# An adaLN block with attention and a top-2 expert layer: K without its shift, V's weights in halves, experts' rows turned four blocks at a time

### What does this kernel compute?

```python
    sa, ca, ga, sb, cb, gb = (mod[:, 0], mod[:, 1], ..., mod[:, 5])   # mod = silu(c) @ wmod
    ...
    h = _layernorm(x, axis=-1) * (1 + ca) + sa
    x = x + ga * _L0_attn_ref(h, wq, wk, wv, wo)      # 16 heads of 128, 8 K/V heads, softmax over 4096 keys
    h = _layernorm(x, axis=-1) * (1 + cb) + sb
    x = x + gb * _L0_ffn_ref(h, router_w, router_b, expert_w, expert_b, proj_w, proj_b, norm_w)
    ...
    # inside _L0_ffn_ref: 8 experts of 2048 x 2048, the two best of each row
    logits = x @ router_w + router_b
    topk_vals, topk_idx = jax.lax.top_k(logits, 2)
    expert_out = silu(x @ expert_w[e] + expert_b[e])
    combined = sum of the two chosen, weighted by softmax(topk_vals)
    y = x + combined @ proj_w + proj_b
    out = norm_w * y / rms(y)
```

### Which lines change?

K no longer gets its bias: the shift adds the same number to all scores of one query, which the softmax cancels. The 16 loads of the shift's columns go into a buffer of their own (over x's first two tile buffers), start once 20 tiles of x are normalized, and their sums stand at units 35 to 56; x's tile 20 waits for them. V's weights are loaded as two halves of columns. Fewer of the experts' weights are converted in the first stage (40 for 48). Choosing and placing are cut into steps that stand between the output projection's evictions. Turning takes one of the 16 column blocks of four row blocks at a time, so an eviction is one operation of 512 columns; 8 gathered blocks are held instead of 6. The biases' operands cover 128 rows, their second part and the ring's offsets come later.

```diff
-SHIFT_POS = list(range(22, 38))
-KBIAS_POS = 37
+SHIFT_POS = [35 + 7 * k // 5 for k in range(16)]
+SHIFT_READ_POS = 58
-NSTG = 6
+NSTG = 8
+GROUPS = [range(lo, min(lo + 4, E + NOV)) for lo in range(0, E + NOV, 4)]
-NCV_KV = 48
+NCV_KV = 40
+    ws_bf = at("ws_bf", [128, 4, D], BF16, 128 * KB)
...
                 if tc == 4:
-                    sp.wait_ge(s_wv, 64)
+                    sp.wait_ge(s_wv[0], 64)
+                if tc == 20:
+                    sp.wait_ge(s_wmm, 2 * DC)
...
-            for i in range(4):
-                g.dma_start(out=wv[:, 4 * i:4 * i + 4, :], ...).then_inc(s_wv, 16)
-            g.wait_ge(s_x[7 % 3], 16 * 3)
+            for hf in range(2):
+                for i in range(4):
+                    g.dma_start(out=wv[:, 4 * i:4 * i + 4, hf * 512:(hf + 1) * 512], ...).then_inc(s_wv[hf], 16)
+            g.wait_ge(s_x[9 % 3], 16 * 4)
             for i in range(4):
                 g.dma_start(out=wk[:, 4 * i:4 * i + 4, :], ...).then_inc(s_wk, 16)
+            g.wait_ge(s_u, 20)
             for n in range(DC, 32):
                 g.wait_ge(s_wmm, n - 3)
                 load_shift_scale(n)
...
             for c in range(NCV_KV):
-                g.wait_ge(s_kvev, 37 + 80 * c // NCV_KV)
+                g.wait_ge(s_kvev, 50 + 72 * c // NCV_KV)
                 convert(c)
...
-                if p == VPOS[0]:
-                    pe.wait_ge(s_wv, 64)
+                if p in (VPOS[0], VPOS[4]):
+                    pe.wait_ge(s_wv[j // 4], 64)
-                if p == KBIAS_POS:
+                if p == VBIAS_POS:
                     pe.wait_ge(s_mod, 3)
-                    shift_products(wk, 16).then_inc(s_kbm, 1)
-                if p == VBIAS_POS:
-                    pe.wait_ge(s_kb, 1)
-                    shift_products(wv, 24).then_inc(s_kbm, 1)
+                    shift_products()
...
-                    a.activation(kst[:, n // 8 % 2, j, :], bank, AF.Identity, bias=kvb[:, j:j + 1],
-                                 scale=1.0).then_inc(s_kvev, 1)
+                    a.copy(kst[:, n // 8 % 2, j, :], bank).then_inc(s_kvev, 1)
...
+            def turn_blocks(m, lo, hi):
+                for c in range(lo, hi):
+                    q = DC * m + c
+                    if c == 0:
+                        for b in GROUPS[m]:
+                            pe.wait_ge(s_gl[b % NSTG], 16 * (b // NSTG + 1))
+                    if q >= 4:
+                        pe.wait_ge(s_xa if q % 2 == 0 else s_xv, (q - 4) // 2 + 1)
+                    for j, b in enumerate(GROUPS[m]):
+                        ins = pe.matmul(P[q % 4][:, j * 128:(j + 1) * 128], stg_at(b)[:, c * 128:(c + 1) * 128],
+                                        ident[:, :], start=True, stop=True)
+                    ins.then_inc(s_gq, 1)
...
-            for e in range(E):
-                turn_block(e)
+            turn_blocks(0, 0, DC)
+            turn_blocks(1, 0, DC // 2)
+            first_block(0, 0)
+            turn_blocks(1, DC // 2, DC)
+            first_block(0, 1)
+            for m in range(2, 5):
+                turn_blocks(m, 0, DC // 2)
+                first_block(0, 2 * m - 2)
+                turn_blocks(m, DC // 2, DC)
+                first_block(0, 2 * m - 1)
+            turn_blocks(5, 0, DC)
...
+            def route_steps(tc, slot):
+                if tc >= 3 and 4 <= slot < 12:
+                    place_step(tc - 3, slot - 4)
+                if tc >= 2 and 7 <= slot < 12:
+                    choose_step(tc - 2, slot - 7)
...
             def expert_biases():
-                v.wait_ge(s_ebl, 32)
+                v.wait_ge(s_ebl, 16)
                 then(v.tensor_copy(ebh[:, :], ebf[:, :]))
-                then(v.tensor_sub(ebl[:, :], ebf[:, :], ebh[:, :]))
-                v.wait_ge(s_ebz, 2)
-                then(v.tensor_scalar_mul(ebc[0:16, :], ebh[:, :], pm[:, 0:1]))
-                then(v.scalar_tensor_tensor(ebc[0:16, :], ebl[:, :], pm[:, 1:2], ebc[0:16, :], ALU.mult, ALU.add))
...
+                then(v.scalar_tensor_tensor(ebc[:, :], ebh[:, :], pm[:, 3:4], ebf[:, :], ALU.mult, ALU.add))
...
             first_blocks()
+            v.tensor_sub(msc[:, 3, :], msc[:, 0, :], msc[:, 1, :]).then_inc(s_d12, 1)
             further_blocks()
-            ring_offsets()
             expert_biases()
...
+            for m in range(len(GROUPS)):
+                modulate_blocks(m)      # 8 of the 16 column blocks; one tensor_scalar of up to 4 x 128 columns each
+                if m == 2:
+                    further_biases()    # the one-hot rows of the further blocks
+                if m == 3:
+                    ring_offsets()
...
-            for e in range(E):
-                modulate(e)
+            modulate_blocks(0, 0, DC)   # ScalarE: the other 8 column blocks, one activation each
+            modulate_blocks(1, 0, 4)
+            for m in range(1, 5):
+                modulate_blocks(m, 4, 12)
+                expert_out(0, 2 * m - 2)
...
```

More of the change, by code:

```diff
@@ L167, in build_program @@
     wc = at("wc", [128, NCOPY, DC * EC], BF16, 180 * KB)
[L168 to L171, removed]
+    stg = at("stg", [128, 6, D], BF16, 168 * KB)
+    stg6 = at("stg6", [128, D], BF16, 104 * KB)
+    stg7 = at("stg7", [128, D], BF16, 64 * KB)
+    ebh = at("ebh", [128, D], BF16, 88 * KB)
+    slf = at("slf", [1, 2, NCH, NOV], F32, 101 * KB)
     pick = at("pick", [128, NOV, 64], F32, 56 * KB)
@@ L264, in u_tile, with stg_at @@
         return u_rings[tc % 4 // 2][:, tc % 2, :]
+    def stg_at(b):
+        s = b % NSTG
+        return stg[:, s, :] if s < 6 else (stg6, stg7)[s - 6][:, :]
     def w_slot(n, e):
@@ L317, in build_program @@
         s_wk = sem("s_wk")
-        s_wv = sem("s_wv")
+        s_wv = [sem(f"s_wv{i}") for i in range(2)]
         s_kg = sem("s_kg")
@@ L409, in build_program @@
         s_sq = sem("s_sq")
-        s_tot = sem("s_tot")
         s_fs = sem("s_fs")
@@ L499, in _ @@
             store_rows(7)
-            for r in range(2):
-                sp.dma_start(out=ebf[8 * r:8 * r + 8, :], in_=expert_b[:, :]).then_inc(s_ebl, 16)
+            sp.dma_start(out=ebf[:, :], in_=bass.AP(expert_b, 0, [[0, 16], [D, 8], [1, D]])).then_inc(s_ebl, 16)
             spill_h2(6)
@@ L625, in _ @@
                     routing_constants()
-            for c in range(NCV_KV, NCV):
-                g.wait_ge(s_av, 22 * STEPS + 5 * (c - NCV_KV))
+                if hd >= 14:
+                    for c in range(4 * hd - 16, 4 * hd - 12):
+                        convert(c)
+            for c in range(NCV_KV + 8, NCV):
+                g.wait_ge(s_av, 22 * STEPS + 5 * (c - NCV_KV - 8))
                 convert(c)
@@ L676, in _ @@
             for b in range(E):
+                if b == 7:
+                    g.wait_ge(s_xs[0], 64)
                 load_rows(b)
@@ L679, in _ @@
             g.wait_ge(s_gi, 2)
-            for w in range(8, 14):
+            for w in range(8, 12):
                 load_weights(w)
-                for b in range(E + 3 * (w - 8), min(NBK, E + 3 * (w - 7))):
+                for b in range(4 * w - 24, min(NBK, 4 * w - 20)):
                     load_rows(b)
-            for w in range(14, NCH * E):
+            for w in range(12, NCH * E):
                 load_weights(w)
@@ L1038, in _ @@
                         turn_group(tc - 2, 3)
-                    if tc > 2 and i == 0:
+                    if tc > 3 and i == 0:
+                        row_ids(tc - 4)
+                    if tc > 2 and i == 1:
                         rank_tile(tc - 3)
@@ L1042, in _ @@
                         route_tile(tc - 2)
-                    if tc > 2 and i == 3:
-                        row_ids(tc - 3)
             turn_group(6, 3)
+            row_ids(4)
             rank_tile(5)
-            for grp in range(4):
-                turn_group(7, grp)
+            turn_group(7, 0)
+            turn_group(7, 1)
             route_tile(6)
+            turn_group(7, 2)
+            turn_group(7, 3)
             row_ids(5)
@@ L1057, in _ @@
             row_ids(7)
-            for e in range(E):
-                turn_block(e)
-            for n in range(NCH):
-                for e in range(E):
[L1064 to L1067, removed]
+            turn_blocks(0, 0, DC)
[9 more added lines that the diff above has]
+            turn_blocks(5, 0, DC)
+            for n in range(NCH):
+                if n > 0:
+                    for e in range(E):
+                        first_block(n, e)
                 for j in range(NOV):
@@ L1203, in mod_tile, with mark @@
                                            acc[:, w % 2, :], ALU.mult, ALU.add).then_inc(s_acc, 1)
[L1205 to L1221, removed]
+            def mark(ins):
+                own[0] += 1
+                ins.then_inc(s_v, 1)
+                return own[0]
@@ new lines, in choose_step @@
+            def choose_step(t, k):
+                if k == 0:
+                    v.wait_ge(s_lg, t + 1)
```

(135 more changed lines are left out.)

117 lines of the change are left out of this document (46 added, 71 removed).

### What does the profiler show before the change?

The page is one execution under the profiler, slowest core; times in us unless marked ns, Lnnn a source line. Parts: engine busy times, 40 slices in busy tenths (PEclk is TensorE's granted clock), DMA queues, the critical chain, the costliest instruction groups (busy, mean ns, idle before and its releaser), DMA issues.

```text
span 2085.3 us, 47196 instructions; the slowest of 8 cores (2064.2 to 2085.3 us)
## 1 busy us (share of the span) xinstructions
PE 1800.7 (86%) x17850; PEld 1197.1 (57%) x17850; DVE 946.5 (45%) x1791; ACT 957.0 (46%) x1554; POOL 211.8 (10%) x406
## 2 busy tenths in 40 slices
PE   1388999999898999999999999972688998986896
PEld 0244455444444666666666664432688998985443
DVE  3166321443222556555542214788853433443465
ACT  0123121222214999889899893333922222221232
POOL 1010100010000000000000100012211211110210
PEclk9999999999999999999999999995799999998898
DMA  9989957899776899999757782557869999997754
GB/s 193 181 206 229 207 98 132 175 162 165 108 147 168 205 230 248 222 236 230 201 133 124 129 175 72 174 171 196 200 134 197 200 201 205 201 209 224 241 185 157
DMA packets 119116, 379.20 MB, mean 182 GB/s; under 512 B 11072, under 2 KB 51040, under 8 KB 100064
## 3 DMA queue, kind: packets, MB, share of 16 engines
q0 software_dynamic: 47872, 171.49, 48.4%
q1 hardware_dynamic: 64240, 170.87, 27.4%
q10 hardware_dynamic: 6784, 33.82, 4.5%
HBM read 439.34 MB, written 96.22 MB: 257 GB/s over the span
## 4 chain that ended last, share of the span: by engine, by line
PE 71%; DMA 12%; DVE 8%; issue 5%; ACT 4%; DVEq 0%; POOL 0%; ACTq 0%; SPq 0%; POOLq 0%
PE ps L880 14%; PE ps L919 10%; PE p L794 10%; PE ps L784 10%; PE ps L922 6%; PE p L759 5%; DMA eo<-eos 3%; DMA wm_bf<-wmod 3%; DMA xin<-xb 3%; PE ps L1088 3%; PE ps L1032 3%; PE p L1088 3%; DMA wv<-wv_t 2%; ACT xt L1638 2%; PE p L721 1%
## 5 line engine op out<-in xcount | busy, mean ns | idle before, releaser
L1616 ACT ACTIVATE pt<-ps,bias_g 128x1024 bf16<-128x1024 f32 x512 | 552.5, 1113 | 56.7 <-PE ps L784 52.9
L794 PEld LDWEIGHTS p<-vg,pt 128*128 128x128 bf16 x4096 | 271.8, 98 | 131.3 <-issue 25.1
L794 PE MATMUL p<-vg,pt 128*128 128x129 bf16 x4096 | 317.7, 220 | 8.7 <-DVE avs L1174 5.5
L784 PE MATMUL ps<-qu,kg 128*128 128x512 bf16 x1024 | 305.6, 380 | 8.1 <-ACT pt L1616 4.8
L1498 DVE COPY wc<-wr 128x2048 bf16 x240 | 163.9, 695 | 226.6 <-PE ps L883 217.4
L880 PE MATMUL ps<-wc,xt 128*128 128x128 bf16 x3840 | 242.6, 223 | 26.2 <-issue 14.0
L880 PEld LDWEIGHTS ps<-wc,xt 128*128 128x128 bf16 x3840 | 233.1, 100 | 30.2 <-issue 29.8
L1672 ACT ACTIVATE eos<-ps 128x128 bf16<-128x128 f32 x368 | 101.6, 279 | 297.0 <-PE ps L883 290.2
L919 PE MATMUL ps<-hring,wk 128*128 128x512 bf16 x736 | 181.4, 391 | 1.8 <-ACT kst L1590 1.6
L922 PE MATMUL ps<-wv,hring 128*128 128x512 bf16 x768 | 172.3, 379 | 1.8 <-ACT vst L1597 1.4
L759 PE MATMUL p<-hown,wq 128*128 128x512 bf16 x512 | 164.1, 379 | 1.8 <-DVE qmx L1149 1.8
(11 more groups left out here) (266 smaller groups left out, 1994.0 us busy)
## 6 DMA issues: line engine op xcount, KB each, us to landing
wmf<-wmod SPq DMA_DIRECT2D x64, 1024.0 KB, 9.6
xin<-xb SPq DMA_DIRECT2D x32, 1024.0 KB, 12.5
wbs<-expert_w POOLq DMA_DIRECT2D x64, 512.0 KB, 11.4
wr<-expert_w POOLq DMA_DIRECT2D x64, 512.0 KB, 14.9
wr<-wbs POOLq DMA_DIRECT2D x64, 512.0 KB, 12.7
wm_bf<-wmod POOLq DMA_DIRECT2D x32, 512.0 KB, 13.4
eo<-eos SPq DMA_DIRECT2D x40, 256.0 KB, 14.3
vs<-vst ACTq DMA_DIRECT2D x16, 528.0 KB, 9.6
```

What stands on the lines that cost most here:

```text
L784: ins = pe.matmul(PS[:, u % 2 * 2 + i, :], kgs[gg % 2][:, kc * 128:(kc + 1) * 128], qu[:, n % 8, :], start=True, stop=True)
L794: ins = pe.matmul(P[qs // 2][:, qs % 2 * 129:qs % 2 * 129 + 129], pt[:, u % 3, i * 512 + qs * 128:i * 512 + (qs + 1) * 128], vgs[gg % 2][: ...
L1616: a.activation(pt[:, u % 3, :], PS[:, u % 2 * 2:(u % 2 + 1) * 2, :], AF.Exp, bias=bias_g[:, gg % 2:gg % 2 + 1], scale=float(1.0 / np.sqrt( ...
```

### How fast was the old version?

| | us |
|---|---|
| median of 3 runs | 2085.11 (2081.01 to 2088.71) |
| the profiled execution | 2086.87 |
| span of its slowest core (core 1), spans of all cores | 2085.3, 2064.2 to 2085.3 |
| TensorE busy | 1800.7 (86%) |
| VectorE, ScalarE, GpSimd busy | 946.5, 957.0, 211.8 |

### Faster or slower?

Faster: a run takes 2.0% less time than it did.

| | before | changed |
|---|---|---|
| median, us | 2084.98 (10 runs) | 2044.66 (9 runs) |
| ratio, 95% interval | 1 | 0.9803 [0.978, 0.9826] |
| profiled execution, spans of the cores | 2064.2 to 2085.3 | 2025.3 to 2045.9 |

What follows compares the result with a forecast made beforehand. Bound by transfers in the first 250 us, a chain of small VectorE operations in the routing's tail, and evictions in the turning. First stage, routing, biases and turning: 24 + 6 + 7 + 16 = 53 us, giving 2032 us, range 2008 to 2062.

Steps and rivals of the forecast that it cites:

- First stage: K and V stage: V's weights earlier, no wait for the shift's columns, no K products; together 24 us saved.
- 18 us for the transfer: Ahead of the K phases: the 17.9 us wait for the shift's columns and their traffic among x's tiles go.
- 5 us for K's products: K phases: K's 3.4 us of products and the waits around them go, 5 us.
- V's weights in halves: Start of V: first units need half the 34.5 us load, may start 17 us earlier; 4 us of it kept.
- The shift's sums: First stage: the shift's loads move to a stretch with DMA 65 to 71% busy, costing 3 us of new waits.
- Routing: Output projection and its tail: interleaved steps should save 6 us of round trips.
- Biases: Bias chain loses its subtraction, one product and the second one-hot copy; ring offsets go behind: 7 us.
- Turning: Turning of experts' rows: wider evictions, 33 us per engine, 27 us less; 16 us kept, as rows and weights must arrive.
- The gain carries through: Experts' stage: weights from the ring's nineteenth on wait for the first chunk's end, so turning's 16 us should carry through.
- The feared way to slower: Shift's 16 loads hold up K's units and x's tile 20; experts' stage gives the rest back: about 2100 us; slower 0.03.

### Why the direction and the range were right and the sum was not

The main cause of the measured gain, by parts put in one after the other: the first stage alone gives 13 us (ratio 0.9938), the routing in steps brings it to 21 us (0.9898), and the biases with the turning by four blocks to 41 us (0.9803). The last step, biases and turning together, is the largest, about 20 us by the times and 16.7 us by the traces: evictions that kept ScalarE and VectorE busy for 65 and 60 us now take 35 and 36 us.

The forecast was 24 + 6 + 7 + 16 = 53 us for first stage, routing, biases and turning; measured were 13, 7 to 9, 3 and about 13. These add up to 36 to 38 of the 40 us.

- **First stage, forecast 24 us, measured 13: the step that failed.** A transfer of the shift's columns, 17.9 us in the chain of waits, was counted at its full length. It was a flight, not a wait. TensorE was busy for 15.5 of the 19 us around it and waited 3.5 us for its end (4.3 us by mean of the cores). The chain lays the whole flight of a transfer over work that went on beside it; in this stretch no more than the engine's idle time was there to be won. A kernel with the first stage changed but V's weights whole shows it: 9 us gained, where the forecast's parts other than the halves (18 us for the transfer, 3 us of new waits taken off, 5 us for K's products) made 20. The part for K's products fits the trace before, 3.4 us of products and 2.1 us of waits beside them, but no run takes it alone.
- **V's weights in halves, forecast 4 us, measured 4.** In two runs that differ in the halves alone, the first eight units end 4.1 us earlier with them and 0.0 without. The first unit started 11.4 us earlier by mean of the cores, where 17 was hoped for. The fifth unit then waited 6.7 us for the second half, which landed near 107 us, against 96 us for the whole load before; x's tiles were issued behind the first half, ahead of that landing, as the forecast had reckoned with.
- **The shift's sums, forecast 3 us of new waits.** No wait for their loads is seen at the sums. But they, 16 at 0.38 us, were moved and not removed, twelve or thirteen of them behind the 40th unit: there the kernel is 24.5 us ahead, at the 64th 16.5 us. Of these 8 us the sums are 5, and 1.8 are a new wait that the profile doesn't explain.
- **Given back, not forecast: 3 to 4 us.** The conversions of experts' weights were fewer (40 for 48), but now run until the end of K. The queries' first weights, issued at that moment, landed after 16 to 20 us instead of 6 to 9, and TensorE waited 2.8 us by mean of the cores. With the last four conversions moved behind them the wait was 0.0 on every core, and the last 16 units took 69.2 us, as in the kernel before.
- **Routing, forecast 6 us, measured 7 to 9.** The way from the output projection's first matmul to the row indices fell from 159.5 to 152.5 us with the turning as before, and to 150.6 us in the whole change. Timed, the steps gave about 8 us on top of the first stage.
- **Biases, forecast 7 us, measured 3.** The chain did become shorter by 7 us or so, but the turning now starts with four gathered blocks, and VectorE waited for them 2.4 us by mean of the cores. With the old chain put back into the changed kernel the way from row indices to turning's end grew from 75.9 to 79.2 us.
- **Turning, forecast 16 us of 27 possible, measured about 13.** From the row indices to the end of the experts' first chunk it took 112.7 us with biases and turning as before and 96.0 us in the whole change: 16.7 us, of which 3.3 are the biases'. TensorE's waits for evictions in the turning fell from 30.8 to 3.8 us by mean of the cores, a fall of 27 us, though 12 us of it is a single wait that came from the biases' chain. That the gathered rows would take a part of it was right, but they took more than the 11 us left for them: TensorE's waits for them rose from about 7 to 27.5 us, 14 us for the first four blocks and 13 behind them. That the end came near 16 us even so is partly luck. TensorE's own work in the turning, the same matmuls, fell from 48.8 to 42.2 us while its granted clock was 0.83 and not 0.69, and the forecast had no term for this; no run takes it apart from the rest. The 13 us behind the first four blocks come in good part from the places, and not from the volume that the forecast named: 8 places for groups of 4 leave each gather waiting for a turned group and then for its flight. With 13 places these waits fell to 5.9 us and the turning ended 5.5 us sooner after its indices; the part that stays on four of the cores wasn't settled, nor was the wait for the first four blocks taken apart.
- **The gain carries through: right.** The kernel is 36.8 us ahead at the end of the experts' first chunk and 39.5 us at the end. By the program, weights from the ring's nineteenth on are loaded when that chunk ends, so the stream of weights (a DMA share of 0.92 to 0.98 from 1560 to 1740 us) starts earlier by the same amount. The feared way to slower, where the experts' stage gives the gain back, did not come: from that chunk's end to the end of the program the profiled executions of all kernels here took 528 to 536 us.

The Trainium skill's page "Perfetto Trace Analysis", section "Optimization Strategy", says to look for the gaps between an engine's instructions and then for what blocks each; here that reading gives 3.5 us where the chain alone suggested 17.9.

### What carries over to other kernels?

A transfer in the chain of waits is a hint where to look; its price here was the engine's idle time in that stretch, so the waits and the busy times of the stretch are read before its length goes into a sum. Work that is moved off a wait still costs its own time where it goes, and background transfers that are paced by progress can end exactly where the next stage wants its first tile. When evictions are made fewer and wider, the next limit can be the group that has to be complete first, as here: more places for it, or a smaller first group (not tried), is the next thing to price.

### What did the runs show of the hardware?

A load of 512 KB for the queries, issued from GpSimd, landed after 5.8 to 9.4 us on the eight cores when no conversions were in flight, and after 16.2 to 20.2 us when two or three of them were still under way; moved ahead of the last four it took 5.9 to 10.1 us again. It landed 3.1 to 6.4 us after the last conversion. The Trainium skill's page "DMA: Bandwidth & Descriptors", section "Issuing engines are not separate DMA queues", says that DMAs started from ScalarE, SyncE or GpSimd all run on the same 16 DMA engines and interleave. Here both the load and the conversions were issued from GpSimd, so no run shows that for different issuing engines.

An eviction of 512 columns with a scale and a shift for each partition took 0.777 us on ScalarE and 0.808 us on VectorE, against 0.688 us for K's eviction with a bias alone, from which it had been estimated. Four blocks in one operation, at 0.2 us for each 128 columns, still replaced operations that took 60 us for 184, or 0.33 us each.

TensorE's granted clock was 0.50, the lower of its two levels (1.2 of 2.4 GHz), from 1400 to 1430 us, where TensorE was busy for 2.92 of 30 us, and 0.84 in the next 20 us, with TensorE busy for 14.29 of them. In the kernel before it was 0.53 from 1400 to 1430 us, 0.50 to 1450 us and 0.57 to 1475 us, with TensorE busy for 5.02 of 30, 2.57 of 20 and 18.05 of 25 us. All of these are of core 5.
